# Two-layer graph network on 12,500 nodes: layer 1's turns of q placed behind the edge sum, and loops over four chunks or steps in place of two

### Which function is being tuned?

```python
def layer(x, src, dst, attr):                      # r = attr[:, :3], d = attr[:, 3:4]
    s, v = split(x[dst])                           # 64 scalars, 32 x 3
    m0 = s @ Wm_ss * d + einsum('eui,ei->eu', v, r) @ Wm_vv + s @ Lm_s
    m1 = (s @ Wm_sv)[:, :, None] * r[:, None, :] + einsum('eui,uw->ewi', v, Wm_vs) * d + einsum(v, Lm_v)
    a0, a1 = split(segment_sum(merge(m0, m1), src))
    u0 = einsum('nu,nv,uvw->nw', xs, a0, Wu_ss) + einsum('nui,nvi,uvw->nw', xv, a1, Wu_vv) + xs @ Lu_s
    u1 = einsum('nu,nvi,uvw->nwi', xs, a1, Wu_sv) + einsum('nui,nv,uvw->nwi', xv, a0, Wu_vs) + einsum(xv, Lu_v)
    return x + merge(u0, u1)
x = layernorm(x + layer0(x)); x = layernorm(x + layer1(x))      # scale factors left out
```

### What was edited?

TensorE's order in layer 1 becomes: all six bilinear rounds, the edge sum of tile t, the first turn of q (tile t - 1), the scalar sums, the second turn, the turn of y, linear. ScalarE's copies of the turned q (`turned_q`) move to answer: the first behind `summed`, the second behind `scalars_out`. Layer 0's order of work stays. The engine loops of all three sweeps, on all engines, take four chunks or steps an iteration: 22 iterations for 44, 22 for 44, and 23 for 46. How many chunks and steps are done, and in what order, stays.

```diff
--- before.py
+++ after.py
@@ -308,9 +308,11 @@
 
             for c in range(2):
                 chunk((c, c // 2, c % 2))
-            with eng.Fori(1, 45) as i:
-                chunk((2 * i, i, 0))
-                chunk((2 * i + 1, i, 1))
+            with eng.Fori(0, 22) as i:
+                chunk((4 * i + 2, 2 * i + 1, 0))
+                chunk((4 * i + 3, 2 * i + 1, 1))
+                chunk((4 * i + 4, 2 * i + 2, 0))
+                chunk((4 * i + 5, 2 * i + 2, 1))
             for c in range(90, NCH):
                 chunk((c, c // 2, c % 2))
 
@@ -322,9 +324,11 @@
 
             for t in range(2 + LAG):
                 static(t)
-            with eng.Fori(4, 48) as i:
-                step((2 * i + 1, i, 1), (2 * i - 6, i - 3, 0))
-                step((2 * i + 2, i + 1, 0), (2 * i - 5, i - 3, 1))
+            with eng.Fori(2, 24) as i:
+                step((4 * i + 1, 2 * i, 1), (4 * i - 6, 2 * i - 3, 0))
+                step((4 * i + 2, 2 * i + 1, 0), (4 * i - 5, 2 * i - 3, 1))
+                step((4 * i + 3, 2 * i + 1, 1), (4 * i - 4, 2 * i - 2, 0))
+                step((4 * i + 4, 2 * i + 2, 0), (4 * i - 3, 2 * i - 2, 1))
             for t in range(97, NCH + LAG):
                 static(t)
 
@@ -332,9 +336,11 @@
 
             for t in range(5):
                 step((t, t // 2, t % 2), (-1, -1, 1))
-            with eng.Fori(2, 48) as i:
-                step((2 * i + 1, i, 1), (-1, -1, 1))
-                step((2 * i + 2, i + 1, 0), (-1, -1, 1))
+            with eng.Fori(1, 24) as i:
+                step((4 * i + 1, 2 * i, 1), (-1, -1, 1))
+                step((4 * i + 2, 2 * i + 1, 0), (-1, -1, 1))
+                step((4 * i + 3, 2 * i + 1, 1), (-1, -1, 1))
+                step((4 * i + 4, 2 * i + 2, 0), (-1, -1, 1))
             for t in range(97, NT + 2):
                 step((t, t // 2, t % 2), (-1, -1, 1))
 
@@ -1302,16 +1308,12 @@
 
                 m = (t - 2, half - 1, b)
                 if layer == 1:
-                    bilinear(0)
-                    bilinear(1)
+                    for r in range(SUMS):
+                        bilinear(r)
+                    sum_edges()
                     turn_q(0)
-                    bilinear(2)
+                    scalar_sums()
                     turn_q(1)
-                    bilinear(3)
-                    bilinear(4)
-                    bilinear(5)
-                    sum_edges()
-                    scalar_sums()
                     turn_y()
                     linear()
                     return
@@ -1602,16 +1604,16 @@
                         load_msgs(layer, (t + 2, half + 1, b))
 
                 if layer == 1:
-                    turned_q(0)
-                    turned_q(1)
                     prods_out(0)
                     prods_out(1)
                     if within(t, 2, NT + 2):
                         deviation(layer, t - 2)
                     features()
                     summed()
+                    turned_q(0)
                     next_msgs()
                     scalars_out()
+                    turned_q(1)
                     turned_y()
                     normal()
                     if within(t, 0, NT - 1):
```

### Where does the old version spend its time?

One profiled execution on the slowest core, in us unless ns is written; L12 is line 12 of the kernel. 1 busy time (PEld: TensorE's weight loads), 2 busy tenths in 40 slices (PEclk: granted clock), 3 DMA queues, 4 the chain that ended last, 5 costly groups with the idle time before them and its releaser, 6 DMA issues.

```text
span 9279.5 us, 170769 instructions
## 1 busy us (share of the span) xinstructions
PE 6366.1 (69%) x52495; PEld 5176.8 (56%) x52495; DVE 5471.0 (59%) x7220; ACT 3839.1 (41%) x12070; POOL 5067.0 (55%) x3778
## 2 busy tenths in 40 slices
PE   3555555555553777777777777777748888888887
PEld 2444443444443666666666666666646666666666
DVE  4555555555554755555565555555536666666666
ACT  1222222222222444444444444444435555555555
POOL 1555555555555255555555555555556666666665
PEclk6677776777776988888888888888878888888888
DMA  6666665666663455555555555555531222122121
GB/s 175 190 190 190 193 189 182 188 188 187 188 189 119 129 178 173 177 182 170 177 176 175 179 175 173 181 175 176 157 102 67 73 74 72 68 74 74 66 74 54
DMA packets 692558, 1372.89 MB, mean 148 GB/s; under 512 B 106047, under 2 KB 500077, under 8 KB 666863
## 3 DMA queue, kind: packets, MB, share of 16 engines
q10 hardware_dynamic: 84636, 590.82, 20.5%
q1 hardware_dynamic: 455091, 499.42, 17.9%
q0 software_dynamic: 152736, 281.45, 9.0%
HBM read 587.20 MB, written 784.08 MB: 148 GB/s over the span
## 4 chain that ended last, share of the span: by engine, by line
PE 37%; another core or an unknown queue 24%; POOL 11%; issue 10%; DVE 9%; ACT 5%; ACTq 2%; SPq 1%; DMA 1%; DVEq 0%; POOLq 0%
PE node_ps L1272 10%; PE prods_ps L1221 7%; POOL q L663 6%; POOL q L690 5%; PE m_ps L1149 3%; DVE zs L963 3%; PE prods_ps L1224 2%; PE turn_ps L1259 2%; PE node_ps L1149 2%; ACT onehot L1669 2%; DVE upd L1009 2%; PE s_ps L1131 2%; PE node_ps L1288 2%; PE prods_ps L1240 2%
## 5 line engine op out<-in xcount | busy, mean ns | idle before, releaser
L606 POOL DMA_INDIRECT slots<-pay,slot x3136 | 3183.9, 1015 | 2188.8 <-issue 1532.4
L663 POOL TENSOR_TENSOR q<-xt,yv 125x2048 f32<-125x2048 f32 (+1 forms) x200 | 918.7, 4594 | 1202.9 <-PE turn_ps L1259 1043.0
L1272 PEld LDWEIGHTS node_ps<-msgs,onehot 128*125 128x125 f32 x6800 | 1045.4, 207 | 462.3 <-issue 439.3
L1272 PE MATMUL node_ps<-msgs,onehot 128*125 128x160 f32 x6800 | 1091.5, 324 | 306.6 <-issue 157.4
L1669 ACT ACTIVATE onehot<-node_iota,msgs 128x125 f32<-128x125 f32 x3400 | 1027.0, 391 | 77.2 <-POOLq L650 77.2
L963 DVE TENSOR_TENSOR zs<-prods_ps,x_t 128x1000 f32<-128x1000 f32 x400 | 470.6, 1197 | 983.7 <-PE prods_ps L1222 487.5
L996 DVE TENSOR_TENSOR work<-prods_ps,yv 125x1024 f32<-125x1024 f32 x800 | 931.6, 1216 | 158.4 <-remote 99.1
L963 DVE TENSOR_TENSOR zs<-prods_ps,spill_tab 128x1000 f32<-128x1000 f32 x400 | 470.1, 1196 | 936.0 <-remote 493.5
L1009 DVE TENSOR_REDUCE upd<-work 125x48 f32<-125x3072 f32 x300 | 1002.9, 3343 | 3.4
L1149 PE MATMUL m_ps<-win,picks_sb 125*128 125x160 f32 x3136 | 759.0, 375 | 247.9 <-ACT pay L1453 189.0
L1453 ACT COPY pay<-m_ps 128x320 f32<-128x320 f32 x784 | 335.7, 428 | 1312.0 <-remote 972.0
(11 more groups left out here) (284 smaller groups left out, 14798.5 us busy)
## 6 DMA issues: line engine op xcount, KB each, us to landing
msgs<-slots ACTq DMA_DIRECT2D x200, 1428.0 KB, 6.1
slots<-zero ACTq DMA_DIRECT2D x183, 1386.0 KB
win<-table SPq DMA_DIRECT2D x784, 160.0 KB
picks<-picks_sb SPq DMA_DIRECT2D x196, 512.0 KB
picks_sb<-picks SPq DMA_DIRECT2D x196, 512.0 KB
table<-tab SPq DMA_DIRECT2D x200, 350.0 KB
slots<-pay,slot POOLq DMA_INDIRECT x3136
spill_in<-spill_sums SPq DMA_DIRECT2D x200, 80.0 KB, 2.0
```

The lines of the kernel that those rows point to most:

```text
L606: g.indirect_dma_start(out=slots[layer][:, :], out_offset=bass.IndirectOffsetOnAxis(ap=slot[q][:, j:j + 1], axis=0), in_=pay[q][:, j, :], ...
L663: g.tensor_tensor(q3[0:HM, VV * i0:].rearrange("p (i u v) -> p i u v", u=V, v=V), xt[nb][0:HM, S:D].rearrange("p (u i) -> p i u", i=3)[:, ...
L1272: te.matmul(node_ps[0:HM, 0:D], onehot[:, j, :], msgs[b][:, j, 0:D], start=(j == 0), stop=False)
```

### How long did it take before?

| | |
|---|---|
| time, median of 3 runs | 9283.66 us (9252.86 to 9293.66) |
| profiled execution | 9281.1 us, span 9279.5 us |
| TensorE clock granted, mean | 0.816 |
| PE (TensorE matmul) busy | 6366.1 us, 69% |
| DVE (VectorE) busy | 5471.0 us, 59% |
| POOL (GpSimd) busy | 5067.0 us, 55% |
| ACT (ScalarE) busy | 3839.1 us, 41% |

### Faster or slower?

Run time went down by 4.1%.

| | before | after |
|---|---|---|
| median | 9275.97 us (9252.86 to 9298.25, 10 runs) | 8884.32 us (8860.66 to 8953.65, 9 runs) |
| profiled execution, span | 9279.5 us | 8844.0 us |
| mean clock granted | 0.816 | 0.836 |

After to before: 0.9586, 95% interval 0.9559 to 0.9613, so 4.1% faster.

A forecast was written before the change was run, and what follows sets the result against it. The prediction took layer 1's closed chain through GpSimd as the bound, then TensorE at 18.6 us a step. From 9284 us it took 540 for the turns and 15 for the loops: about 8730 us, range 8610 to 8870.

The forecast's parts named there:

- the mechanism of the turns: Layer 1: q's turns behind the edge sum take GpSimd's 10.2 us off the chain; step 24.1 to 18.6 us, 540 us saved.
- the term for the loops: All three sweeps: four chunks or steps an iteration leave out 67 jumps, each under 1 us on VectorE, saving 15 us.
- TensorE then bounds the step at 18.6 us: Layer 1's step: 17.2 us of TensorE at full clock plus 1.4 us waiting for VectorE's products.
- the way to a slower kernel: Four-step bodies no longer kept: 10 us at each of 67 jumps, about 9840 us; chance of slower 0.03.

### Why was the prediction wrong?

The change made the kernel 4.1% faster (8884.32 us for 9275.97), by the turns of q behind the edge sum; the loops of four took a quarter of the turns' gain back. The forecast was 8730 us, at most 8870. It was right in direction and in the mechanism of the turns, and wrong in the term for the loops: of the 154 us between forecast and time, some 140 are that term (15 us saved in the forecast, some 127 lost as measured).

**That the turns open the chain of layer 1: right, and right in size.** The claim was that TensorE's turn of q waited in every step for GpSimd, and that behind the edge sum it would not. The chain of the old order ran through GpSimd's outer product and two adds, 10.2 us, with TensorE idle 4 us before the turn. With the turns alone moved the kernel took 0.9449 of the kernel before (0.9424 to 0.9474), and layer 1's 99 steps fell from 2364.7 to 1838.1 us: 526.6 us, for the 540 forecast (the step before was 23.9 us on average, where one pair of outer products had given 24.1). That is the main cause of the measured outcome.

**That TensorE then bounds the step at 18.6 us: right, its two parts less so.** The sum was 17.2 us of TensorE's own work at full clock, from busy time times granted clock, and 1.4 us of waits. With the turns alone moved, the work was 1739.70 / 99 = 17.6 us, with the granted clock at 1.00 (0.88 before), and the step 18.57 us. The 1.0 us left are the waits for VectorE's products and for ScalarE's copy of the turned q: 59.8 and 34.5 us in 99 steps (us in total, times, longest).

```profile
PE prods_ps L1221 <- DVE zs L963: 40.4, 99, 0.4
PE m_ps L1284 <- ACT q_t L1555: 34.5, 99, 0.7
PE prods_ps L1224 <- DVE zs L963: 19.4, 99, 0.2
```

The two errors of 0.4 us cancel, which is luck in the size and not in the mechanism.

**That the four-step loops save 15 us: wrong, in sign and in size.** This is the step that failed: 67 of 134 jumps left out were to save 15 us. I priced the jump by what it cost while bodies were kept (under 1 us on VectorE), and saved half of the jumps. Doubling the bodies changed the price of those that stay. The four-step loops alone made the kernel before 1.17% slower (1.0068 to 1.0166, about 107 us of 9108); put on top of the moved turns they cost 0.9586 - 0.9449 = 0.0137, about 127 us of 9276 (a difference of ratios from two chips, some 35 us either way). The instruction queues went from 52 and 43 packets to 468 and 262, so bodies were fetched again in each iteration. No row before showed what a body of four would do; the 52 packets showed only that those of two were kept. I had named the loss as the way to a slower kernel, and even worked out that 2 us a jump would take back 134 us of the gain. But I left it out of the forecast, whose sum kept -15 us, and the range's upper end was 14 us short. The Trainium skill (Runtime: NRT & Kernel Launch, Instruction fetch mechanics) states that a taken branch whose target isn't in the current window forces a fetch before execution goes on. The traces agree: TensorE issues nothing for 2.41 us at such a jump of layer 1.

**Where the loops' cost lies:**

- In layer 1 it is TensorE's jump: 2.41 us with nothing issued, then 3.6 us of matmuls at a granted clock of 0.53, in all 22.38 us for a step that is 18.57 us without it. 1921.5 - 1838.1 = 83.4 us, or 22 jumps at 3.8 us. With all other loops at four, and TensorE's at two or its layer 1 written out without a loop, layer 1 took 1838.0 and 1837.9 us.
- The same stall cost nothing in layer 1 with the old order of turns (2364.6 us against 2364.7), where TensorE waited 4 us for q behind the jump. The turns took away the slack in which the stall would have been hidden. So the two halves of the change work against each other.
- In layer 0 the stall that was shown to cost time is ScalarE's, at its jump: 155 us of stall in 21 waits of 7.4 us. With the turns moved and only this one loop at four layer 0 took 3768.5 us; with it and TensorE's loops at two, and the rest at four, 3612.1 us on the same chip, and the kernel took 0.9412 of the kernel before (0.9381 to 0.9443), no more than with the turns alone.
- In the chunk sweep VectorE stalled over 100 us at its jumps with loops of four (120.5 us of waits, where 9.5 stand with loops of two), and the sweep took 2735.3 us against 2734.7.

**What stays open.** ScalarE's stall of 155 us in layer 0 lengthened it by 147 us while TensorE's loop was at two steps, but by only 50 and 77 us in two kernels with TensorE's at four too: the one with the loops alone changed, and the changed kernel with TensorE's layer 1 written out (all against 3593.2 us with every loop at two, turns moved, on the same chip). These two have the same code in layer 0, so single traces of it differ by 27 us. Why the loss is smaller with TensorE's longer body was not tried, nor was TensorE at four with ScalarE at two; so how the loss of layer 0 in the changed kernel divides is not shown. Nor was a three- or six-step body, so where a body stops being kept is known only between bounds. The chunk sweep was 24 us shorter in the changed kernel. On another chip it took 2729.5 us with loops of two, and 2731.1 and 2716.3 us in two kernels with the same loops of four: with 15 us between equal code, no gain of the fewer jumps is shown.

### What carries over to other kernels?

When one engine waits for a chain through two others in every step, look for work of the next step that can be put ahead of the wait: here the order of TensorE's instructions, with ScalarE's copies moved to answer, was worth 5.5%. Unroll an engine's loop only as far as its body is kept, one engine at a time, and read the instruction queue's packets before and after: a count that grows with the number of iterations says that bodies are fetched again. Whether a jump waits for it shows at the first instruction behind the jump, as "issue", and whether that wait costs time only in the length of the sweep. And a possible loss that can be priced belongs in the sum with its likely price, not only in the sentence on what could go wrong.

### What did the runs show of the hardware?

- A jump to a loop body that is kept costs almost nothing: layer 1 took 1838.1 us with TensorE's loop at two steps and 1837.9 us without a loop. Where the body isn't kept, the engine stands 2.4 us on TensorE in layer 1, 7.4 us on ScalarE in layer 0 and 4.7 us on VectorE in the chunk sweep (one jump in the changed kernel's timeline). The changed kernel's extra bytes on q8, the queue whose count follows TensorE's loops, are 6.82 MB, over 45 iterations of layers 0 and 1 about 150 KB each.
- Bounds on the body that is kept, in instructions that do work (from the counts of the stretches): TensorE kept two steps of layer 0, 2 x 480 matmuls and weight loads (6 packets on q8 from 3200 to 6500 us), and did not keep four of layer 1, 4 x 414 (177 packets from 6950 to 8500 us). ScalarE kept four steps of layer 1, 4 x 38 (no wait for "issue"), and not four of layer 0, 4 x 58 (155 us of it). Waits and register work come on top.
- Instructions fetched in a straight line hid wholly behind the work: 137 packets in 1550 us of layer 1, and no wait for "issue".
- The stall costs TensorE twice, as the granted clock behind it is 0.53 over 3.6 us, after 1.00 in front of it: 3.8 us for a gap of 2.4.
